# A transformer block on one core: all matrix products in plain fp32 instead of split fp32r

**Profile.** How to read it: one execution, slowest core, us unless ns; L and a number is a source line. 1 busy time by engine, 2 the same in 40 slices (tenths; PEclk the granted TensorE clock), 3 DMA queues, 4 the chain that set the end, 5 groups by cost and what they waited for, 6 DMA issues and landing times.

```text
span 360.6 us, 7676 instructions
## 1 busy us (share of the span) xinstructions
PE 319.3 (89%) x2796; PEld 281.1 (78%) x2796; DVE 275.6 (76%) x776; ACT 200.9 (56%) x326; POOL 72.6 (20%) x156
## 2 busy tenths in 40 slices
PE   0889169936999999999999999999999999879895
PEld 0878055735699969995999599959996999469895
DVE  7796985677888798879888988898889877546522
ACT  1056238334656765677567747674768476824331
POOL 1026010062007100710072007200720071000000
PEclk9999757985999999999999999999999999998999
DMA  6990002000200120013001300030101010100010
GB/s 171 268 343 21 2 5 79 4 0 22 80 1 3 51 84 3 1 36 99 2 0 31 104 2 1 16 120 2 49 2 52 2 50 2 52 0 2 2 49 33
DMA packets 12522, 16.61 MB, mean 46 GB/s; under 512 B 1489, under 2 KB 11189, under 8 KB 12482
## 3 DMA queue, kind: packets, MB, share of 16 engines
q1 hardware_dynamic: 12482, 16.08, 15.3%
HBM read 13.69 MB, written 2.38 MB: 45 GB/s over the span
## 4 chain that ended last, share of the span: by engine, by line
PE 74%; DVE 8%; issue 6%; SPq 5%; DMA 2%; ACT 2%; POOL 2%; DVEq 0%; ACTq 0%; POOLq 0%
PE psum L245 31%; PE psum L528 16%; PE psum L485 9%; PE psum L472 7%; PE psum L453 5%; PE psum L429 3%; SPq L273 2%; DMA gate<-in_b 2%; PE psum L643 2%; PE psum L498 2%; SPq L265 1%; DVE qk_sum L927 1%; PE psum L524 1%; ACT arena L759 1%; DVE kT L982 1%
## 5 line engine op out<-in xcount | busy, mean ns | idle before, releaser
L759 ACT ACTIVATE arena<-psum 128x1024 f32<-128x1024 f32 x64 | 61.7, 1025 | 8.6 <-PE psum L472 8.1
L366 POOL TENSOR_TENSOR arena<-arena,gain 128x288 f32<-128x288 f32 x16 | 12.2, 760 | 190.1 <-DVE arena L963 190.1
L774 ACT ACTIVATE arena<-psum 128x512 f32<-128x512 f32 (+1 forms) x40 | 22.1, 553 | 49.3 <-PE psum L245 49.1
L1037 DVE TENSOR_TENSOR hid_lo<-arena,hid_hi 128x512 fp32r<-128x512 f32 (+1 forms) x40 | 25.7, 644 | 27.8 <-ACT hid_hi L774 27.8
L453 PE MATMUL psum<-ident_r,qk_stack 128*128 128x128 f32 x256 | 29.8, 264 | 17.6 <-DVE qk_stack L974 11.7
L528 PE MATMUL psum<-w_hi,hid_hi 128*128 128x288 f32 x144 | 44.5, 309 | 0.0
L453 PEld LDWEIGHTS psum<-ident_r,qk_stack 128*128 128x128 f32 x256 | 27.1, 150 | 19.9 <-ACT gate_rows L797 8.1
L528 PE MATMUL psum<-w_lo,hid_hi 128*128 128x288 f32 x144 | 42.5, 295 | 0.0
L528 PE MATMUL psum<-w_hi,hid_lo 128*128 128x288 f32 x144 | 42.4, 295 | 0.0
L485 PE MATMUL psum<-arena,v_ext 128*32 128x256 f32 x512 | 34.9, 391 | 0.4 <-ACT arena L759 0.3
L245 PE MATMUL psum<-xs_hi_mlp,w_hi 128*128 128x256 f32 x144 | 29.6, 287 | 1.6 <-DVE xs_tail_mlp L913 1.6
(11 more groups left out here) (142 smaller groups left out, 794.5 us busy)
## 6 DMA issues: line engine op xcount, KB each, us to landing
x_ln<-in_x SPq DMA_DIRECT2D x8, 288.0 KB, 3.6
arena<-in_x SPq DMA_DIRECT2D x8, 288.0 KB, 3.2
out<-arena SPq DMA_DIRECT2D x8, 288.0 KB, 2.2
arena<-in_w_mod SPq DMA_DIRECT2D x1, 1296.0 KB, 12.2
arena<-in_w SPq DMA_DIRECT2D x1, 1296.0 KB
arena<-in_w SPq DMA_DIRECT2D x1, 1152.0 KB
arena<-gate_scratch SPq DMA_DIRECT2D x8, 144.0 KB, 3.5
gate<-gate_scratch SPq DMA_DIRECT2D x8, 144.0 KB, 3.2
```

The costliest lines, as they stand in the source:

```text
L366: nc.gpsimd.tensor_tensor(q_gained[:, t, :].rearrange("p (h d) -> p h d", d=HD), qk_norm[:, t, 0:H].rearrange("p (h d) -> p h d", d=HD), g ...
L759: nc.scalar.activation(prob[:, u % 4, :].rearrange("p (c n) -> p c n", c=2), psum[:, score_bank(u):score_bank(u) + 2, :], ACT.Exp).then_in ...
L774: last = nc.scalar.activation(dst[:, i % 2, 0:n], psum[:, hidden_bank[i % 2], 0:n], ACT.Gelu_apprx_tanh)
L1037: nc.vector.tensor_tensor(hid_lo[:, i % 2, 0:n], hidden[:, i % 2, 0:n], hid_hi[:, i % 2, 0:n], ALU.subtract).then_inc(s_hs, 1)
```

**Timings so far.**

- time, median of 3 (lowest to highest): 364.31 us (364.09 to 364.46)
- profiled execution: its time / its span: 362.46 us / 360.6 us
- TensorE matmul busy: 319.3 us (89%), 2796 records
- VectorE busy: 275.6 us (76%)
- ScalarE busy: 200.9 us (56%)
- GpSimd busy: 72.6 us (20%)
- chain that ended last: PE 74%, DVE 8%, issue 6%

**Computes.**

```python
mod = silu(c) @ w_mod + b_mod                  # (8, 1728)
sh_msa, sc_msa, g_msa, sh_mlp, sc_mlp, g_mlp = split(mod, 6)
xn = ln(x) * (1 + sc_msa) + sh_msa
q, k, v = split_heads(xn @ w_qkv + b_qkv)      # 288 -> 864
q, k = ln(q) * g_q, ln(k) * g_k
o = softmax(q @ k.T * 18 ** -0.5) @ v
x = x + g_msa * (o @ w_proj + b_proj)          # 288 -> 288
xn2 = ln(x) * (1 + sc_mlp) + sh_mlp
x = x + g_mlp * (gelu(xn2 @ w1 + b1) @ w2 + b2)  # 288 -> 1152 -> 288
```

**Patch.**

- Weights and activations stay whole; each product is in plain fp32. A dense product is three matmuls (two tiles of 128 rows, and 32 rows plus the bias row) instead of seven; the second MLP product has nine instead of 28 for each tile of tokens. The qkv product is done in two halves of 432 columns.
- q and k of a head lie in 19 of 32 rows, four heads to a transposed tile, so there are 16 transposes for q and k of a sequence instead of 32; the output of attention needs 6 instead of 10.
- Scale and shift of the layer norm are applied before the transpose, as rows broadcast to 128 partitions from memory.
- qkv runs two sequences ahead; the low parts' subtractions and second copies are gone; b2 times the gate is added to the residual.

```diff
-        def dense(pe, dst, hi, lo, tail, cols, act_moves):
-            terms = [(hi(0), w_hi[:, 0, cols]), (hi(1), w_hi[:, 1, cols]),
-                     (hi(0), w_lo[:, 0, cols]), (hi(1), w_lo[:, 1, cols]),
-                     (lo(0), w_hi[:, 0, cols]), (lo(1), w_hi[:, 1, cols]),
-                     (tail, w_tail[:, cols])]
-            for n, (a, w) in enumerate(terms):
+            def dense(dst, act, tok, cols, act_moves):
+                for k in range(3):
+                    rows = P if k < 2 else TAILB
+                    a, w = act[0:rows, k, tok], w_main[:, k, cols] if k < 2 else w_tail[:, cols]
+                    lhsT, rhs = (w, a) if act_moves else (a, w)
+                    last = nc.tensor.matmul(dst, lhsT, rhs, start=(k == 0), stop=(k == 2))
...
+            def qkv(n, t, half):
...
+                dst = psum[:, b, QKV_AT:512] if half == 0 else psum[:, b + 1, 0:HALF_QKV]
+                last = dense(dst, xT[0][0], slice(t * P, (t + 1) * P), slice(half * HALF_QKV, (half + 1) * HALF_QKV), False)
...
             def scores(p, u):
...
-                        rows = slice(HALF * j, HALF * j + SROWS)      # 55 rows, fp32r
+                        rows = head_rows(u, j, SROWS)                 # 19 rows, fp32
                         last = nc.tensor.matmul(...)                  # 4 matmuls of 256 columns in both
...
-                        for n, (a, w) in enumerate(((hid_hi, w2_hi), (hid_hi, w2_lo), (hid_lo, w2_hi))):
-                            last = nc.tensor.matmul(psum[:, t, 0:H], a[:, i % 2, tok], w[:, f, :],
-                                                    start=False, stop=(f == FT - 1 and n == 2))
+                        last = nc.tensor.matmul(psum[:, t, 0:H], hidden[:, i % 2, tok], w_down[:, f, :],
+                                                start=(f == 0), stop=(f == FT - 1))
...
+            for p in range(SEQS):                                     # TensorE's order, the no-shift case
+                scores(p, 0), scores(p, 1)
+                if older: down(p - 2, MU - 1)
+                scores(p, 2), values(p, 0), scores(p, 3)
+                if ahead: qkv(p + 2, 0, 0)
+                scores(p, 4)
+                if ahead: qkv(p + 2, 0, 1)
+                values(p, 1), scores(p, 5), scores(p, 6), scores(p, 7), values(p, 2)
+                if ahead: qkv(p + 2, 1, 0)
+                values(p, 3)
+                if ahead: qkv(p + 2, 1, 1)
+                ...  # attn_transpose, up(m, 0), o_transpose, up(m, 1), project, then down, up and qk_transpose in turns
...
+            def ln_scale(which, n):
...
+                    last = nc.vector.scalar_tensor_tensor(z[which][:, t, :], ln_source(which, n)[:, t, :], ln_mv[which][:, t, 0:1],
+                                                          scale_rows[which][:, 1, :], ALU.subtract, ALU.mult)
...
+            def add_gated_b2(p):
...
+                nc.vector.tensor_tensor(x2[p % 3][:, :, :], x2[p % 3][:, :, :],
+                                        gated_b2[:, :].rearrange("p (o n) -> p o n", o=1).broadcast_to((P, TILES, H)),
+                                        ALU.add).then_inc(s_x2b, 1)
```

More of the change, by code:

```diff
@@ new lines, in dit_block @@
+        hidden = sb("hidden", [P, 2, 2 * SEQ])
+        x2 = [sb(f"x2_{i}", [P, TILES, H]) for i in range(3)]
+        x_res = sb("x_res", [P, TILES, H])
+        y = sb("y", [P, TILES, H])
+        attn = sb("attn", [P, GROUPS, SEQ])
+        o_norm = sb("o_norm", [P, TILES, H])
+        prob = sb("prob", [P, 4, 4 * SEQ])
+        oT = sb("oT", [P, 3, SEQ])
+        x_ln = [sb(f"x_ln_{i}", [P, TILES, H]) for i in range(2)]
+        both = ("qkv", "mlp")
+        z = [sb(f"z_{n}", [P, TILES, H]) for n in both]
@@ new lines, in dit_block @@
+        scale_rows = [sb(f"scale_rows_{n}", [P, 2, H]) for n in both]
+        gate1 = sb("gate1", [P, H])
+        gate2 = sb("gate2", [P, H])
+        gated_b2 = sb("gated_b2", [P, H])
+        xT = [[sb("xT_qkv", [P, 3, SEQ])], [sb(f"xT_mlp{i}", [P, 3, SEQ]) for i in range(2)]]
+        qk_norm = [sb(f"qk_norm_{i}", [P, TILES, NORM_HEADS, HROWS]) for i in range(2)]
+        squares = sb("squares", [P, TILES, QK])
+        qT = sb("qT", [P, GROUPS, SEQ])
+        kT = sb("kT", [P, GROUPS, SEQ])
@@ L130, in dit_block @@
+        v_ext = [sb(f"v_ext_{i}", [P, TILES, NH, VW]) for i in range(3)]
         ident = sb("ident", [P, P])
-        ident_r = sb("ident_r", [P, P], F32R)
-        ones_r = sb("ones_r", [P, P], F32R)
         cond = sb("cond", [KM, 3, SEQS])
@@ L187, in dit_block @@
[L187 to L192, removed]
+            return 6 if u == 1 else 2 if u % 2 == 0 else 0
@@ new lines, in qkv_bank @@
+        def qkv_bank(n, t):
+            return 0 if n < 2 and t == 1 else 6
+        s_ident0, s_ident, s_const = sem("identity_zeroed"), sem("identity_ready"), sem("constants_made")
+        s_ones, s_rows1 = sem("silu_row_set"), sem("bias_ones_set")
+        s_vz, s_qkz = sem("v_padding_set"), sem("qk_padding_set")
+        s_cond, s_g = sem("cond_loaded"), sem("gains_loaded")
+        s_mod1, s_mod2, s_b2 = sem("w_mod_msa_loaded"), sem("w_mod_rest_loaded"), sem("b2_loaded")
+        s_raw = {n: sem(f"{n}_loaded") for n in ("qkv", "proj", "w1")}
@@ L227, in dit_block @@
         block = ctx.enter_context(nc.Block())
-        def passes(engine, body):
-            for p in range(SEQS):
-                body(p, p < SEQS - 2, p < SEQS - 1, p >= 1, p >= 2)
-        def dense(pe, dst, hi, lo, tail, cols, act_moves):
-            terms = [(hi(0), w_hi[:, 0, cols]), (hi(1), w_hi[:, 1, cols]),
-                     (hi(0), w_lo[:, 0, cols]), (hi(1), w_lo[:, 1, cols]),
-                     (lo(0), w_hi[:, 0, cols]), (lo(1), w_hi[:, 1, cols]),
-                     (tail, w_tail[:, cols])]
-            for n, (a, w) in enumerate(terms):
-                lhsT, rhs = (w, a) if act_moves else (a, w)
-                last = nc.tensor.matmul(dst, lhsT, rhs, start=(n == 0), stop=(n == len(terms) - 1))
-            return last
+        weight_cols = {"qkv": slice(W_QKV, W_QKV + 3 * H), "proj": slice(W_PROJ, W_PROJ + H), "w1": slice(W_1, W_1 + MLP)}
@@ new lines, in load_gate2, with load_gated_b2, store, load_weights @@
+            def load_gate2(m):
+                sp.wait_ge(s_yg, TILES * m)
+                sp.dma_start(gate2[:, :], row_of(m, 5)).then_inc(s_g2, 16)
+            def load_gated_b2(m):
+                sp.wait_ge(s_x2b, m)
+                sp.dma_start(gated_b2[:, :], row_of(m, 6)).then_inc(s_gb, 16)
+            def store(m):
+                sp.wait_ge(s_y, TILES * m + TILES)
+                sp.dma_start(out_seqs[m], y[:, :, :]).then_inc(s_out, 16)
+            def load_weights(n):
+                c = weight_cols[n]
+                sp.dma_start(w_main[:, :, c], w_full[:, :, c]).then_inc(s_raw[n], 16)
+                for rows in (slice(0, TAIL), slice(TAIL, TAILB)):
+                    sp.dma_start(w_tail[rows, c], w_tails[rows, c]).then_inc(s_raw[n], 16)
@@ L308, in store @@
-            def store(m):
-                sp.wait_ge(s_y, m * TILES + TILES)
-                sp.dma_start(out_seqs[m], y[:, :, :]).then_inc(s_out, 16)
-            passes(sp, body)
+                    for h in range(4):
+                        at_row = HROWS * h + HD
+                        sp.dma_start(qT[at_row:at_row + 1, :, :], shiftT[h:NH:4, :]).then_inc(s_md, 16)
+                if p >= 2:
+                    load_gate2(p - 1)
+                    store(p - 2)
+                if p + 4 < SEQS:
+                    load_scale(0, p + 4)
@@ L395, in body, with mod_product @@
+            pool.wait_ge(s_const, 1)
+            for n in range(3):
+                ln_power(0, n)
+            for p in range(SEQS):
+                if p + 3 < SEQS:
+                    ln_power(0, p + 3)
                 ln_power(1, p)
-                copy_mod(1, p)
-            passes(pool, body)
         @block.tensor
         def _(pe):
-            pe.wait_ge(s_silu, 1)
-            pe.wait_ge(s_modraw, 32)
-            def mod_product(dst, lhs, rhs):
+            def mod_product(dst, lhs, kind):
@@ L424, in ln_transpose, with mod_rows_product @@
-            def ln_transpose(which, n, j):
+                    last = nc.tensor.matmul(dst, lhs(k, rows), mod_w[0:rows, k, kind * H:(kind + 1) * H],
+                                            start=(k == 0), stop=(k == 2))
+                return last
+            def mod_rows_product(kind, bank):
+                return mod_product(psum[0:SEQS, bank, 0:H], lambda k, rows: silu[0:rows, k, :], kind)
+            def dense(dst, act, tok, cols, act_moves):
[4 more added lines that the diff above has]
+                    last = nc.tensor.matmul(dst, lhsT, rhs, start=(k == 0), stop=(k == 2))
+                return last
@@ L426, in ln_transpose @@
+            def ln_transpose(which, n):
                 pe.wait_ge(s_z[which], n + 1)
-                rows = P if j < 2 else TAIL3
                 for t in range(TILES):
```

(275 more changed lines are left out.)

1128 lines of the change are left out of this document (367 added, 761 removed).

**Forecast.** TensorE was taken to bound the loop, a pass growing from about 36 to 49 us. Setup 42, first pass 28, 5 x 49, 40 + 38 and 24 gave 417 us, with waits 422 us, range 396 to 455.

**After the run.** Slower: a run takes 40.0% more time than it did.

The kernel took 509.97 us (median; 509.29 to 511.70) against 364.38 us: a ratio of 1.400, 95% interval 1.396 to 1.404. The forecast of 422 us had the side right and the size far too small. Executions of one kernel differ by up to 6% here, so each ratio is taken from those within 1.5% of the kernel's fastest, while a median is of all.

A forecast was written before the change was run, and what follows sets the result against it.

The forecast's parts named there:

- 0.49 us from the gate products: Price of one plain fp32 matmul of 288 columns: two records of 0.245 us each, 3.7 times fp32r's 0.133 us.
- subtractions and copies on VectorE and ScalarE free nothing: VectorE and ScalarE have slack, so the subtractions and copies that go away free no time on the path.
- strongest way to a faster kernel: Full-width fp32 products at two column passes, not four: dense part 16 us less per pass, kernel near 295 us; faster 0.03.
- Seven matmuls (0.93 us) become three (1.47 us): Dense products, per pass: qkv 5.6 to 8.8 us, projection 1.9 to 2.9, first MLP product 7.4 to 11.8.
- The clock, which the sum left at full: TensorE in the loop: busy 39.96 of 40 us at full granted clock; passes were priced from there.
- the forecast had 28 us: First pass, which is without MLP: 28 us in the sum.
- forecast as ending near 42 us: Setup: shrinks as no weight is split, so the loop starts near 42 us instead of 53.
- 7 to 8 forecast: Scores per pass: 3.2 us become 7 to 8, as 32 fp32 matmuls of 0.43 us, two heads side by side.
- some waits of the attention chain: Addition for waits in attention, taking the forecast from the summed 417 us to 422 us.
- counted as 54: Transposes per pass: 54 of 0.08 to 0.11 us become 42 of 0.11, from 5.5 to 4.6 us.
- the 417 us that were summed: Whole kernel: 42 + 28 (first pass) + 5 x 49 + 40 + 38 (passes without qkv) + 24 (last MLP and store).

**Why the prediction was wrong.**

**The main cause, and the part that was right.** The kernel is 146 us slower because TensorE, already busy 89% of the span, got more to stream. A plain fp32 matmul of 288 columns takes 0.485 us, one in fp32r 0.133: 3.65 times as long. Three matmuls instead of seven do not make up for that. A pass of the steady loop grew from 36.3 to 54.3 us, 15 of these 18 us in the dense products (37.5 us for 22.4) and 3 in the scores. With the same three (or nine) matmuls on operands rounded once to fp32r, the kernel took 397.9 us (381.7 to 405.3) instead of 510.0, although the granted clock then fell to 0.70 to 0.76; at equal clock the difference is 192 to 199 us by an estimate (span times clock, 280 to 288 against 479). The prediction's price, 0.49 us from the gate products, was right, and so was its judgement that subtractions and copies on VectorE and ScalarE free nothing. The Trainium skill's "FP8 and Floating Point Precision", section "TensorE Precision Notes", says true fp32 makes four passes through the array; the 3.65 is near that. The prediction's strongest way to a faster kernel, products at two passes, did not come.

**The step that failed: "Seven matmuls (0.93 us) become three (1.47 us)", each priced by its columns alone.** The third matmul of a dense product has 33 rows of weights and its neighbours 128. Every change between the two, which the sum had at nothing, cost about 0.2 us (0.15 where a transpose follows), and with each the next weights were loaded only after the matmul before, not under it. That is about 5 us a pass: the first MLP product took 14.2 us for 11.8 predicted, qkv 10.3 for 8.8, the projection 3.7 for 2.9. The second MLP product, whose weights all have 128 rows, took 0.485 us a matmul as forecast, 8.7 us for 18, and 9.3 with the changes that fall on its first matmuls. With the 33 rows padded to 128 and the columns unchanged the kernel took 469.3 us, so this step is 41 of the 88 us by which the forecast was short. The kernel before shows no such loss: its tail had 98 rows, and 14 matmuls took 14 x 0.118 us.

**The clock, which the sum left at full.** The mean granted clock was 0.939, so about (1 - 0.939) x 509.8 = 31 us were lost to 1.2 GHz. About 16 us of that fell on the first pass, which has no MLP: its mean was 0.69 over 51 us (64.2 to 115.5), where the forecast had 28 us, and 0.51 from 58 to 96 us. The trace of the kernel before had the sign of it: 0.79 over the 35.3 us of its own first pass. What brings the clock down was not found.

**The setup, forecast as ending near 42 us, ended at 64.2.** The first modulation weights landed only at 19.8 us; then two qkv products of 10.3 and 13.6 us (the second partly at half clock) stood in the setup instead of one, with 7.4 us between them for the first sequence's square roots and reads on VectorE, and a wait of 4.0 us for the third layer norm behind. The forecast took the weights that are no longer split for a gain, and its account of the setup has no second qkv product, which running two sequences ahead puts there. This is read from the trace; no run took the second product out of the setup.

**Smaller terms.** The scores took 6.5 us a pass for 7 to 8 forecast: two pairs of heads that follow each other, four heads in four groups of rows, took 1.09 us together, hardly more than one pair (1.06). With the scores alone in fp32r the kernel took 488.6 us, so their net cost was 21 us; exp, 1.02 us each, then paced part of the stretch. The forecast had 5 us for some waits of the attention chain; TensorE's waits for exp came to 13 us in the whole kernel, three of them in each of the last two passes. The transposes before were counted as 54 where a pass has 62; their 5.5 us is right for 62.

Together, against the 417 us that were summed: 22 us in the setup, 23 in the first pass, 33 in the next five (54 to 60 us each for 49), 4 in the one after and 10 in the last with its MLP. That is 92 of the 93 us up to the span of 509.8 us; the changes of rows and the clock are spread over these parts.

**What to carry to other kernels.**

Price a change of number format on TensorE by columns streamed: plain fp32 took 3.65 times as long per column as fp32r here, so replacing a split into seven fp32r matmuls by three fp32 ones lost on a kernel that TensorE bounds, though it took 202 us of work off the other engines. Count the changes in the number of weight rows too, and pad a short tail to full height where its neighbours are full (33 rows beside 128 here; 98 beside 128 cost nothing that shows). Read the clock of every stretch before using a price at full clock, and list what a deeper run-ahead moves into the setup.

**What the runs showed of the hardware.**

- A third matmul over 128 rows in place of 33, at equal columns, made 12 records take 2.59 us instead of 3.18: about 0.2 us for each change between 33 and 128 rows of weights, with the weight loads idle for 0.33 us before it.
- Plain fp32 scores of 19 rows by 256 columns, with heads in different groups of 32 rows: four matmuls of two heads took 1.06 us, eight of four heads 1.09 us.
- The mean granted clock was lower when TensorE's dense products were lighter: 0.939 to 0.945 with all in fp32, 0.860 to 0.892 with the second MLP product in fp32r, 0.695 to 0.757 with all dense products, 0.648 to 0.687 with the scores too, where TensorE was busy 47 of 50 us. With the scores alone in fp32r it hardly moved, 0.923 to 0.934. With all dense products in fp32r it ate 64 of the 192 us saved in the fastest execution and 94 of the 199 in the slowest (both estimates from span times clock). The fp32r kernel before held 1.00 in its steady loop.
- The Trainium skill's "TensorE: Matmul & The Clock Gate", section "HAM oscillation — how this bites in real kernels", lays such falls to waits between bursts of matmuls. The kernel with matmuls put into the waits of the setup agrees for its own stretch (1.00 for 0.78 in the one execution traced), but the fall came later all the same, at 94% busy. Which property of the attention stretch brings the clock down (rows, output columns, or the kind of product) was not isolated and stays open.
